# Second attention: the products with V in two halves of 256 queries, each between a pair of scores and two maxima

## The edit

Before, a step of TensorE was: a slot, scores of pair 0, a slot, scores of pair 1, the slots in between, the products of 512 queries, the last slot. Now it is twice: scores of a pair, products of 256 queries, two slots (the second time the rest of the slots). The four matmuls of a step's products become eight with half as many columns each. The waits of the products stand ahead of the first half, the signal behind the second.

```diff
-            def products(g, k, par):
+            def products(g, k, par, part):
 
                 half, kc = k // 8, k % 8
-                if k == 0:
-                    pe.wait_ge(sem["va"], nth(g))
-                pe.wait_ge(sem["exq"], nth_free(g * 32, 2 * k + 1))
-                if kc == 0:
-                    pe.wait_ge(sem["osb"], nth_free(g * 2, half - 1))
+                if part == 0:
+                    if k == 0:
+                        pe.wait_ge(sem["va"], nth(g))
+                    pe.wait_ge(sem["exq"], nth_free(g * 32, 2 * k + 1))
+                    if kc == 0:
+                        pe.wait_ge(sem["osb"], nth_free(g * 2, half - 1))
+                q = TB // 2 * part
                 for j in range(HG):
-                    last = mm(bank(7)[32 * j:32 * j + 32, :], VA[par][:, kc, j, :],
-                              EX1[(2 * k + j // 2) % 4][:, TB * (j % 2):TB * (j % 2) + TB], start=(kc == 0), stop=(kc == 7))
-                last.then_inc(sem["av"], 1)
+                    x = TB * (j % 2) + q
+                    last = mm(bank(7)[32 * j:32 * j + 32, q:q + TB // 2], VA[par][:, kc, j, :],
+                              EX1[(2 * k + j // 2) % 4][:, x:x + TB // 2], start=(kc == 0 and part == 0), stop=(kc == 7 and part == 1))
+                if part == 1:
+                    last.then_inc(sem["av"], 1)
...
-                    cuts = [mine[0:1], mine[1:2], mine[2:-1], mine[max(2, len(mine) - 1):]]
-                    for part in range(4):
+                    cuts = [mine[0:2], mine[2:]]
+                    for part in range(2):
+                        if k < 15:
+                            scores(g, k + 1, par, part)
+                        elif kind == "body":
+                            scores(g + 1, 0, 1 - par, part)
+                        products(g, k, par, part)
                         for idx in cuts[part]:
                             pslot(g * SLOTS + (PRO + idx), (idx, kind), g, par)
-                        if part == 2:
-                            products(g, k, par)
-                        elif part < 2 and k < 15:
-                            scores(g, k + 1, par, part)
-                        elif part < 2 and kind == "body":
-                            scores(g + 1, 0, 1 - par, part)
```

## The computation

```python
p = jnp.einsum('bsd,ed->bse', x, Wv) + bv
p = p.reshape(b, s, h, dk).transpose(0, 2, 1, 3)
q = k = v = p
scores = jnp.einsum('bhqd,bhkd->bhqk', q, k) / math.sqrt(dk)
attn = jax.nn.softmax(scores, axis=-1)
out = jnp.einsum('bhqk,bhkd->bhqd', attn, v)
```

## Where the time went without the edit

| | before |
|---|---|
| median of 3 runs | 1783.22 us (1773.75 to 1789.88) |
| profiled execution | 1791.51 us, span 1789.7 us |
| PE busy, of the span | 1568.3 us (88%) |
| DVE busy | 1419.0 us (79%) |
| ACT busy | 1090.7 us (61%) |
| share of the chain that ended last: PE, DVE | 51%, 12% |
| the stretch 1000 to 1150 us, inside the second attention | PE 134.10, DVE 139.20, ACT 109.39 us busy, granted TensorE clock 1.00 |

### One profiled run, no edit

The page is one execution under the profiler, slowest core; times in us unless marked ns, Lnnn a source line. Parts: engine busy times, 40 slices in busy tenths (PEclk is TensorE's granted clock), DMA queues, the critical chain, the costliest instruction groups (busy, mean ns, idle before and its releaser), DMA issues.

```text
span 1789.7 us, 30388 instructions
## 1 busy us (share of the span) xinstructions
PE 1568.3 (88%) x7976; PEld 920.7 (51%) x7976; DVE 1419.0 (79%) x2708; ACT 1090.7 (61%) x1458; POOL 301.7 (17%) x187
## 2 busy tenths in 40 slices
PE   3767769999999976899888888888888888999998
PEld 3555557766767755522333333333333324777776
DVE  5687779887888878766999999999999972666666
ACT  2222257777777764144777777777777776555655
POOL 0112200000000001400000000000000003877786
PEclk9787789999999986555999999999999999999999
DMA  8000058798989974600111111111111102322331
GB/s 284 8 9 9 3 119 155 167 163 166 153 165 163 162 171 182 220 32 31 37 37 37 37 37 37 37 37 37 37 37 37 37 14 74 84 78 84 84 86 51
DMA packets 98618, 151.94 MB, mean 85 GB/s; under 512 B 34368, under 2 KB 44936, under 8 KB 97672
## 3 DMA queue, kind: packets, MB, share of 16 engines
q1 hardware_dynamic: 89360, 134.67, 32.3%
q10 hardware_dynamic: 9216, 16.78, 3.3%
HBM read 134.22 MB, written 33.42 MB: 94 GB/s over the span
## 4 chain that ended last, share of the span: by engine, by line
PE 51%; DVE 12%; SPq 12%; issue 5%; DMA 2%; ACT 2%; POOL 0%; DVEq 0%; ACTq 0%; POOLq 0%
PE PD L1313 15%; SPq L375 12%; PE PC L1327 11%; DVE MX L863 10%; PE PD L1327 4%; PE PC L321 3%; PE PC L323 2%; PE PC L322 2%; PE PA L321 2%; PE PA L323 2%; PE PA L322 2%; PE PB L321 2%; PE PB L323 2%; PE PB L322 2%; DMA GB<-gd 1%
## 5 line engine op out<-in xcount | busy, mean ns | idle before, releaser
L863 DVE TENSOR_REDUCE MX<-PC 128x1 f32<-128x512 f32 x704 | 459.1, 682 | 67.5 <-PE PC L1327 34.2
L1049 ACT ACTIVATE EX<-PA 128x1024 f32<-128x1024 f32 x256 | 262.0, 1023 | 218.1 <-PE PA L1300 156.7
L1327 PE MATMUL PC<-R,L 30*128 30x512 f32 x704 | 303.4, 525 | 62.2 <-DVE MX L863 60.1
L1313 PE MATMUL PD<-EX,VA 128*32 128x512 f32 x2048 | 292.0, 644 | 0.7 <-ACT EX L1049 0.6
L1327 PEld LDWEIGHTS PC<-R,L 30*128 30x128 f32 x704 | 118.7, 195 | 317.5 <-DVE MX L863 302.8
L1049 ACT ACTIVATE EX<-PB 128x1024 f32<-128x1024 f32 x256 | 260.8, 1019 | 0.0
L561 POOL TENSOR_TENSOR HF<-AH,GB 128x512 f32<-128x512 f32 x128 | 209.5, 1640 | 150.0 <-DVE AH L906 149.7
L769 DVE TENSOR_TENSOR HF<-SU,GB 128x512 f32<-128x512 f32 x256 | 176.9, 691 | 64.6 <-DMA GB<-gd 40.9
L863 DVE TENSOR_REDUCE MX<-PD 128x1 f32<-128x512 f32 x320 | 217.9, 681 | 12.3 <-PE PC L1327 9.8
L999 ACT ACTIVATE HH<-HF 128x512 fp32r<-128x512 f32 (+1 forms) x264 | 165.4, 627 | 50.4 <-DVE HF L769 48.4
L906 DVE SCALAR_TENSOR_TENSOR AH<-PB,COL,S 128x512 f32<-128x512 f32 x128 | 95.8, 749 | 118.0 <-ACT S L1093 110.1
(11 more groups left out here) (236 smaller groups left out, 2680.5 us busy)
## 6 DMA issues: line engine op xcount, KB each, us to landing
GB<-gd SPq DMA_DIRECT2D x512, 128.0 KB, 6.8
GB<-gd ACTq DMA_DIRECT2D x64, 256.0 KB, 3.3
L<-lsc SPq DMA_DIRECT2D x16, 512.0 KB, 4.0
R<-rsc SPq DMA_DIRECT2D x16, 512.0 KB, 4.8
od<-OSB SPq DMA_DIRECT2D x32, 256.0 KB, 2.1
lsc<-phd SPq DMA_DIRECT2D x8, 512.0 KB, 4.4
rsc<-phd SPq DMA_DIRECT2D x8, 512.0 KB, 8.2
WUL_RAW<-in_w_up SPq DMA_DIRECT2D x1, 2080.0 KB, 10.7
```

The costliest lines, as they stand in the source:

```text
L863: nc.vector.tensor_reduce(MX[gp][:, half, j, c4, h:h + 1], mb, AX.X, ALU.max).then_inc(sem["red"], 1)
L1049: fn(EX1[(2 * k + pair) % 4][:], (PA, PB)[pair][:], ACT.Exp, scale=SCALE).then_inc(sem["exq"], 1)
L1313: last = mm(bank(7)[32 * j:32 * j + 32, :], VA[par][:, kc, j, :], EX1[(2 * k + j // 2) % 4][:, TB * (j % 2):TB * (j % 2) + TB], start=(kc ...
L1327: mm(mb, L[gp][32 * j:32 * j + MR, P * c:P * c + P], R[gp][32 * j:32 * j + MR, TB * h:TB * h + TB], start=True, stop=True).then_inc(sem["m ...
```

## Expected

A TensorE-VectorE loop was taken to bound each second-attention step at 2.70 us. Saving 46 us, less 14 for output-copy stalls and some 6 for extra instructions, gave 26 us net: 1757 us, range 1722 to 1795.

## On the chip

The change made the kernel slower: 1878.55 us median (1847.65 to 1905.01, 4 runs) against 1778.49 us before (1757.71 to 1789.88, 4 runs). The profiled execution took 1847.65 us (before: 1791.51 us).

What follows compares the result with a forecast made beforehand.

Steps and rivals of the forecast that it cites:

- a loop between TensorE and VectorE: Second attention: a chain of waits between the two engines goes round once per step and sets its 2.70 us.
- 0.60 us per reduction: VectorE in the second attention: four reductions take 2.40 us, leaving about 0.3 us of a step idle.
- A half of the products: TensorE's 0.99 us of products per step, cut in two: each half estimated at about 0.53 us, start-up included.
- The rival account in the prediction: Product halves cost 0.7 us and hold the maxima up: step 2.85 us, 1821 us; slower by over 1%: chance 0.20.
- The loop in which a half of the products waits for its exponentials: Each half follows its exponentials by about half a step; they take 1.2 us with hand-overs, so a step takes 2.52 us.
- the sum for the new order: Second attention: 256 steps x 0.18 = 46 us saved, less 14 for stalls and some 6 for instructions: 26 us net.
- the one stall foreseen: Twice per group the output's copy lies between exponentials and next first half: about 0.45 us, 32 times, 14 us.
- the doubled count of product instructions: TensorE's product instructions in the second attention, doubled by the cut: some 6 us given back in all.

## Review

### Why the prediction was wrong

The prediction said 1757 us, faster than before; the kernel took 1878.55 us.

The main cause. Cutting the products in halves adds 16 instructions of TensorE per step, 512 to one turn of its loop over two groups: 1544 matmuls and weight loads where there were 1032. That loop no longer stays with the engine. At each of its six jumps back TensorE stood still twice for about 3.2 us, 38.3 us in all (the sum of the twelve waits), for which the profile names no releaser; the queue that carries instructions moved 76 packets instead of 18. Behind the standstills the granted clock was 0.50 for 10 to 50 us. The six groups with a jump took 352.5 us together (55.0, 63.2, 52.3, 61.7, 64.5 and 55.9), where six undisturbed groups of the same kernel take 252.8: 99.7 us. With nothing changed but this loop written out, so that there is no jump, the kernel took 1793.23 us against 1879.18 with the loop and 1791.67 before, on one chip. With the halves alone, in the old order, and the loop kept, it took 1972.0 us, against 1846.49 for the kernel before on its chip: the instruction count is harmful without the new order.

How the loss divides is seen when executions with the same mean granted clock are compared, for each has its clock on record:

| mean clock | one kernel | the other |
|---|---|---|
| 0.872 | before: 1846.27 us | the change: 1847.65 us |
| 0.879 to 0.881 | before: 1835.09, 1836.15 us | the change, loop written out: 1803.51, 1801.67 us |
| 0.809 | before, loop written out: 1936.46 us | halves in the old order, with the loop: 1969.17 us |

At an equal clock the new order saves some 30 us (second row) and the standstills cost about as much, 33 us (third row), so the change as a whole comes out about even (first row, from two comparisons on different chips). What makes it slower is that its clock is lower: 0.832 to 0.872 in four executions and 0.826 to 0.891 in six later ones, beside which the median of before was 0.914. An estimate of the price: over the 18 executions of the kernel before on two chips the time rises by 13.5 us for every 0.01 of mean clock, each within 4 us of a straight line; the six later executions of the change lie 6 to 12 us above that line. The 86 us between the two forms of the loop are then 38 us of standstills and some 47 us of clock (medians 0.8535 and 0.8885).

The Trainium skill, page "Runtime: NRT & Kernel Launch", section "Instruction fetch mechanics", says that an engine's instruction memory is refilled in blocks of 16 KiB and holds 2048 instructions for TensorE, and that a taken branch whose target is not in the current window of two such blocks waits for a fetch. This trace agrees with the blocks: 58 packets more carried 0.96 MB more, 16.6 KB each. It agrees with a limit, but not at two blocks, which the page gives as 256 instructions each: loops of 1032 and of 1288 matmuls and loads per turn brought no standstill (18 and 20 packets), one of 1544 did (76). The exact number is not shown here, since instructions that only wait or count are in the loop too and were not counted.

The steps of the prediction, one by one:

- That a step is bound by a loop between TensorE and VectorE, and that VectorE could go at 0.60 us per reduction, was right. In the new order the chain of waits is TensorE's alone and undisturbed steps take 2.39 us instead of 2.70.
- A half of the products was put at 0.53 us and takes 0.57. The rival account in the prediction, that it costs 0.7 us, did not come true; cut, but left in the old place, an undisturbed group took 44.1 us against 44.0.
- The loop in which a half of the products waits for its exponentials did not hold a step at the 2.52 us that I took. That the sum for the new order came out nearly right all the same was luck: the step gained more than forecast, and the borders between the halves of 512 queries cost more than the one stall foreseen: with the loop written out, eight steps at full clock, from one start of the first scores to the next (869.94 to 891.06 us), took 2.88, 2.43, 2.39, 2.39, 2.39, 2.84, 2.27 and 3.53 us. The first holds the wait for the output's copy (foreseen, about 0.45 us), the sixth the transpose of the maxima, the last a wait of about 0.6 us for the maxima, which VectorE computes and which go through memory. Such waits came to 17.2 us in all in that execution, where the kernel before had a single one of 0.2 us. That they come back too late because steps are shorter and the scores stand a slot earlier is argued, not tried. A group at full clock takes 42.1 us instead of 44.0: 16 x 1.9 = 30 us, against 26 forecast.
- The step that failed was to price the doubled count of product instructions at "some 6 us", as if each cost only its own issue. What counts is whether the loop that they sit in still stays with the engine: the medians of the two forms of the loop lie 86 us apart (some 54 by their ratios to before), of which 38 are the standstills and the rest the lower clock.
- The sum had no term for the clock: every price in it was read at 1.00. Before, it was at half for the first 90 us of this stretch and then at 1.00 for nearly all of the rest. After, counted in windows of 5 us, it was at half for 255 us of 800, in which 61 steps were done: 4.2 us per step, part of the standstills among them, where one at full clock takes 2.6 on the average. The last 55 of the 255 us began not at a jump but some 2 us behind a wait of 0.94 us for the maxima.
- Even without the jumps, the 30 us of the new order do not arrive: 1793.23 us is no faster than before, because the mean clock was lower (median 0.8885 against 0.914, some 34 us by the price above). In its profiled execution the clock was at half for 145 us, and waits of 1.18 to 1.74 us for the maxima stood at four borders between halves. That these waits are what has the clock taken down was not tried, and they are not the only thing that stood ahead of a fall: one fall, with 45 us at half clock behind it, came behind a wait of 0.65 us, and changing every second group only, which keeps the loop short, took 1898.07 us and lost the clock three times with no wait above 0.57 us ahead. What takes the clock down where there is no jump stays open.

The Trainium skill, page "TensorE: Matmul & The Clock Gate", section "What's actually happening", says that the array's clock is gated down by default and released by activity. The falls behind standstills agree with that. That the clock stays at half for tens of microseconds with TensorE busy in 10.00 of 10.00 us is in the windows and is not explained by that sentence.

### What to carry to other kernels

Before splitting matmuls inside a hardware loop, count the instructions of one turn of that loop on that engine, not only their busy time: 512 more cost 86 us between the two forms of the loop and left nothing of a gain of 30 us in the steps. The signs in a profile are idle spells released by "issue" of about 3 us at the period of the loop, together with more packets on the instruction queue; writing the loop out takes the spells away. When a stretch runs with TensorE nearly full, look at its granted clock beside each idle spell, for what follows the spell can cost more than the spell: 45 us at half clock followed one of 0.65 us, while one of 1.15 us was followed by 20 us at full clock. And where the clock differs from execution to execution, compare times at the same mean clock before naming what a change costs: here that separates 30 us of gain, 33 to 38 us of standstills and the loss by the clock from one another.

### What the runs showed of the hardware that was not expected

- A jump back of a loop that no longer stays with the engine costs two standstills of about 3.2 us (2.83 to 3.54 in the profiled execution), with about 1.5 us of work between them, not one.
- The granted clock of one and the same kernel in this stretch differs from run to run: the kernel before took 1761.66 us at a mean clock of 0.932 and 1904.04 us at 0.830 on one chip. Its median clock was 0.870 there and 0.914 on another chip; why is not shown. Every profiled execution began the stretch at half clock and stayed there for about 10 to 145 us.
- At half clock TensorE's records show it busy for 93% of the time (115.91 of 125 us), and the clock still did not rise in all these 125 us (kernel before with the loop written out, from 1080 us).
- At half clock the first group of the stretch, from its first exponentials to the copy of V that its last products release, took 68.1 us in the kernel before, 63.9 us in the change with the loop written out and 64.0 us in a later execution of the change. At full clock a group takes 44.0 us against 42.1. So the new order gained about 4.1 us in a group there, against 1.9 at full clock.
